# A relational graph layer with residual layernorm: pow two groups at a time, and the order of the pipeline redone

## The edit

Pow, variance and shift are made for two groups at once for groups 0 to 11, and for one group, or a half of the last, behind them. TensorE projects all four graphs of a group in a row (the last group in two halves), then transposes group g+2, then aggregates group g-1. VectorE measures a group one pass later than before. The bias is written to PSUM by ScalarE for every group but the first, where VectorE does it, in place of a TensorE product for groups 0 and 1; matmuls of ones open the banks and stand in for the warm-up transposes. x of group 0 is loaded by the scalar queue, the bias by the sync queue, and the other loads wait for W. Of the last three groups, ScalarE normalises all of group 13 and half of groups 14 and 15, VectorE the other halves. The loop of stores and loads in the sync queue, between the two pieces of it shown, stays as it was.

```diff
@@ -27,13 +26,12 @@
 AHEAD = 8
 MASKS = 4
 VALS = 3
-WARM_UP = 16
-FILLED = 2
+PAIRED = 12
 STEEP = 1024.0
 
-NORM_POOL = {LAST - 1: (), LAST: ()}
-NORM_ACT = {LAST - 1: (0, 1, 2, 3), LAST: ()}
-NORM_DVE = {LAST: (0, 1, 2, 3)}
+NORM_POOL = {LAST - 2: (), LAST - 1: (), LAST: ()}
+NORM_ACT = {LAST - 2: (0, 1, 2, 3), LAST - 1: (0, 1), LAST: (0, 1)}
+NORM_DVE = {LAST - 1: (2, 3), LAST: (2, 3)}
 
 
...
@@ -204,6 +203,16 @@
         def norm_dve(g):
             return NORM_DVE.get(g, ())
 
+        def unit(g, i=0):
+
+
+            return g // 2 + 1 if g < PAIRED else PAIRED // 2 + g - PAIRED + i + 1
+
+        def of_unit(tile, g, i=0):
+            if g < PAIRED:
+                return tile[:, g // 2 * 2:g // 2 * 2 + 2, :]
+            return tile[:, g:g + 1, span(parts(g)[i])]
+
         def through(of, g):
 
...
@@ -217,6 +226,8 @@
         @block.sync
         def _(sp):
             sp.dma_start(w_nat[:, 0, :], w_loop).then_inc(w_in, 16)
+            sp.dma_start(bias_f[:, 0, :], b_loop.partition_broadcast(128)).then_inc(bias_in, 16)
+            sp.dma_start(bias_f[:, 1, :], bg_loop.partition_broadcast(128)).then_inc(bias_in, 16)
 
             def load_x(g):
                 sp.dma_start(rows[:, g, :, :], x_g[g]).then_inc(x_in[g], 16)
@@ -227,7 +238,8 @@
             def store(g, graphs):
                 sp.dma_start(out_g[g, :, span(graphs), :], rows[:, g, span(graphs), :]).then_inc(stored, 16)
 
-            load_x(0)
+
+            sp.wait_ge(w_in, 16)
             for g in range(1, AHEAD):
                 load_x(g)
                 load_adj(g - 1)
@@ -243,7 +255,7 @@
                     load_adj(g + AHEAD - 1)
                 if g + AHEAD < GROUPS:
                     load_x(g + AHEAD)
-            sp.wait_ge(o_dve, through(norm_dve, LAST) + 1)
+            sp.wait_ge(o_dve, through(norm_dve, LAST))
             store(LAST, parts(LAST)[1])
             wait_all_stored(sp)
...
@@ -267,40 +279,37 @@
 
         @block.gpsimd
         def _(pool):
+            pool.memset(ones[:, :].bitcast(F32), 1.0).then_inc(ones_ready, 1)
             pool.memset(ident[:, :], 0.0).then_inc(ident_cleared, 1)
-            pool.memset(shares[:, :].bitcast(F32), 1.0 / HALF).then_inc(const_ready, 1)
-            pool.memset(minus_half[:, :], -0.5).then_inc(const_ready, 1)
+            pool.memset(minus_half[:, :, :], -0.5).then_inc(half_ready, 1)
...
-            pool.wait_ge(const_ready, 2)
-
-            def make_rstd(g):
-                for i, graphs in enumerate(parts(g)):
-                    pool.wait_ge(var_ready, upto(g, i))
-                    pool.tensor_tensor(rstd[:, g, span(graphs)], var_eps[:, g, span(graphs)],
-                                       minus_half[:, span(graphs)], ALU.pow).then_inc(rstd_ready, 1)
+            pool.wait_ge(half_ready, 1)
+
+            def make_rstd(g, i=0):
+                pool.wait_ge(var_ready, unit(g, i))
+                half = minus_half[:, 0:2, :] if g < PAIRED else minus_half[:, 0:1, span(parts(g)[i])]
+                pool.tensor_tensor(of_unit(rstd, g, i), of_unit(var_eps, g, i), half, ALU.pow)\
+                    .then_inc(rstd_ready, 1)
 
             def normalise(g):
-                if norm_pool(g):
-                    pool.wait_ge(shift_ready, g + 1)
-                    for b in norm_pool(g):
-                        ts = pool.tensor_scalar(rows[:, g, b, :], rows[:, g, b, :], rstd[:, g, b:b + 1],
-                                                shift[:, g, b:b + 1], ALU.mult, ALU.add)
-                    ts.then_inc(o_pool, 1)
-
-            for g in range(GROUPS):
-                if g >= 1:
-                    normalise(g - 1)
+                pool.wait_ge(shift_ready, unit(g))
+                for b in norm_pool(g):
+                    ts = pool.tensor_scalar(rows[:, g, b, :], rows[:, g, b, :], rstd[:, g, b:b + 1],
+                                            shift[:, g, b:b + 1], ALU.mult, ALU.add)
+                ts.then_inc(o_pool, 1)
+
+            for g in range(0, PAIRED, 2):
                 make_rstd(g)
+                normalise(g)
+                normalise(g + 1)
+            make_rstd(LAST - 3)
+            normalise(LAST - 3)
+            make_rstd(LAST - 2)
+            make_rstd(LAST - 1)
+            make_rstd(LAST, 0)
+            make_rstd(LAST, 1)
 
             wait_all_stored(pool)
             pool.wait_ge(general_ready, 1)
...
+            def ones_into(bank):
+                return pe.matmul(bank, ones[:, :], ones[:, :].unsqueeze(1).broadcast_to([128, 4, 128]),
+                                 start=True, stop=True)
+
+            def touch_banks():
+
+                for i in range(4):
+                    mm = ones_into(hg_ps[i // 2][:, i % 2 * 2:i % 2 * 2 + 2, :, :].rearrange("p b a d -> p (b a) d"))
+                mm.then_inc(banks_touched, 1)
+
+            def keep_busy(i, n):
                 for _ in range(n):
-                    pe.transpose(hg_ps[0][:, 0, 0, :], ident[:, :], ident[:, :])
+                    ones_into(xT_ps[i][:, :].rearrange("p (b d) -> p b d", b=4))
 
...
-            def project_hi(g, graphs, clear=False):
-                for b in graphs:
-                    for i, w in enumerate((wcat_hi, wcat_lo)):
+            def project_hi(g, i):
+                for b in parts(g)[i]:
+                    for w in (wcat_hi, wcat_lo):
                         pe.matmul(hg_ps[g % 2][:, b, :, :], xT_hi[:, g % 2, b * N:(b + 1) * N], w[:, :, :],
-                                  start=clear and b % 2 == 0 and i == 0, stop=True, skip_group_check=True)
-
-            def project_lo(g, graphs):
-                for b in graphs:
+                                  start=False, stop=True, skip_group_check=True)
+
+            def project_lo(g, i):
+                for b in parts(g)[i]:
                     mm = pe.matmul(hg_ps[g % 2][:, b, :, :], xT_lo[:, g % 2, b * N:(b + 1) * N], wcat_hi[:, :, :],
                                    start=False, stop=True, skip_group_check=True)
-                return mm
-
-            def project(g, graphs):
-                project_hi(g, graphs)
-                return project_lo(g, graphs)
+                mm.then_inc(hg_done, 1)
 
...
+            pe.wait_ge(ones_ready, 1)
+            touch_banks()
+            keep_busy(0, 1)
             pe.wait_ge(ident_ready, 1)
-            keep_busy(WARM_UP)
             pe.wait_ge(wg_in, 16)
             pe.transpose(sum_ps[1][:, 0, :], wg_nat[:, 0, :], ident[:, :]).then_inc(wgT_done, 1)
             pe.wait_ge(w_in, 16)
             pe.transpose(sum_ps[0][:, 0, :], w_nat[:, 0, :], ident[:, :]).then_inc(wT_done, 1)
+            keep_busy(0, 1)
             pe.wait_ge(wgT_copied, 1)
-            pe.matmul(hg_ps[1][:, 0, 0, :], w_nat[:, 0, :], wgT[:, 0, :], start=True, stop=True)\
+            pe.matmul(xT_ps[1][:, 0:128], w_nat[:, 0, :], wgT[:, 0, :], start=True, stop=True)\
                 .then_inc(wprod_done, 1)
+            keep_busy(0, 1)
             transpose_x(0)
 
-
             pe.wait_ge(wlo_ready, 2)
-            pe.wait_ge(hi_ready, 1)
-            project_hi(0, range(GB), clear=True)
-            pe.wait_ge(lo_ready, 1)
-            project_lo(0, range(GB))
-            pe.wait_ge(bias_step, 2)
-            add_bias(0, start=False).then_inc(hg_done, 1)
-            transpose_x(1)
-
-            for s in range(2, GROUPS + 2):
-                p = s - 1
-                if p < GROUPS:
-                    if p >= 2:
-
-                        pe.wait_ge(vals_ready, upto(p - 2))
-                    if p < FILLED:
-                        add_bias(p, start=True)
-                    else:
-
-                        pe.wait_ge(bias_filled, p - FILLED + 1)
-                    pe.wait_ge(hi_ready, p + 1)
-                    project_hi(p, range(0, 2))
-                    pe.wait_ge(lo_ready, p + 1)
-                    mm = project_lo(p, range(0, 2))
-                    if p == LAST:
-                        mm.then_inc(hg_done, 1)
-                if s < GROUPS:
-                    transpose_x(s)
-                if p < LAST:
-                    project(p, range(2, 3))
-                aggregate(s - 2)
-                if p < LAST:
-                    project(p, range(3, 4)).then_inc(hg_done, 1)
-                if p == LAST:
-                    project(p, range(2, 4)).then_inc(hg_done, 1)
+            keep_busy(1, 2)
+
+            for g in range(GROUPS):
+                pe.wait_ge(hi_ready, g + 1)
+
+                if g == 0:
+                    pe.wait_ge(first_filled, 2)
+                else:
+                    pe.wait_ge(bias_filled, g)
+                project_hi(g, 0)
+                if g == 0:
+                    transpose_x(1)
+                pe.wait_ge(lo_ready, g + 1)
+                project_lo(g, 0)
+                if g + 2 < GROUPS:
+                    transpose_x(g + 2)
+                if g >= 1:
+                    aggregate(g - 1)
+            project_hi(LAST, 1)
+            project_lo(LAST, 1)
```

(230 more changed lines are left out.)

## The computation

```python
def _direction(x, W, Wg, b, bg, adj, rel_ids):
    h = x @ W.T
    g = h @ Wg.T
    vals = (h[:, :, None, :] + b) * jax.nn.sigmoid(g[:, :, None, :] + bg)
    onehot = (adj[..., None] == rel_ids).astype(h.dtype)
    return jnp.einsum('bnmr,bmrd->bnd', onehot, vals)
...
out = _direction(node, W_fwd, Wg_fwd, b_fwd, bg_fwd, adj_mat, rels)
out = out + _direction(node, W_bwd, Wg_bwd, b_bwd, bg_bwd, adj_t, rels)
out = out + _direction(node, W_loop, Wg_loop, b_loop, bg_loop, adj_t, rel1)
return jax.nn.relu(out)
...
x = _layernorm(x + _L0_gnn_ref(x, nodemask, adj, ...), axis=-1)   # eps 1e-5, over the last axis
```

## Baseline

| what | value |
|---|---|
| time, median of 3 runs | 70.09 us (69.82 to 70.22) |
| the profiled execution's own time | 70.34 us |
| its span in the profile | 68.6 us |
| busy: TensorE, VectorE, ScalarE, GpSimd | 55.7, 50.4, 44.7, 43.0 us |
| DMA | 12.92 MB, mean 189 GB/s |
| chain that ended last | TensorE 72%, VectorE 12%, issue 4%, ScalarE 4%, GpSimd 4% of the span |

### Profiler output for the unedited kernel

How to read it: one execution, slowest core, us unless ns; L and a number is a source line. 1 busy time by engine, 2 the same in 40 slices (tenths; PEclk the granted TensorE clock), 3 DMA queues, 4 the chain that set the end, 5 groups by cost and what they waited for, 6 DMA issues and landing times.

```text
span 68.6 us, 1324 instructions
## 1 busy us (share of the span) xinstructions
PE 55.7 (81%) x409; PEld 50.7 (74%) x409; DVE 50.4 (74%) x124; ACT 44.7 (65%) x87; POOL 43.0 (63%) x83
## 2 busy tenths in 40 slices
PE   1998598999999999999999999999999959532100
PEld 1995495989899999898989889898989849320000
DVE  0003503389999999899998999998999985799520
ACT  0712437698988898979797797979796880206200
POOL 5000600000898989879798989898797989895300
PEclk9999999999999999999999999999999999995555
DMA  0659999999306997989877999989324150505190
GB/s 0 182 143 276 307 290 291 284 296 276 102 0 179 272 245 231 281 234 271 251 192 223 260 299 275 264 245 275 103 64 137 25 153 0 153 2 151 53 253 0
DMA packets 25942, 12.92 MB, mean 189 GB/s; under 512 B 848, under 2 KB 25936, under 8 KB 25936
## 3 DMA queue, kind: packets, MB, share of 16 engines
q1 hardware_dynamic: 25232, 12.52, 67.0%
q10 hardware_dynamic: 704, 0.33, 1.7%
HBM read 8.65 MB, written 4.19 MB: 187 GB/s over the span
## 4 chain that ended last, share of the span: by engine, by line
PE 72%; DVE 12%; issue 4%; ACT 4%; POOL 4%; DVEq 0%; ACTq 0%; POOLq 0%
PE hg_ps L345 22%; PE sum_ps L365 22%; PE hg_ps L350 10%; PE xT_ps L332 10%; PE hg_ps L324 5%; DVE stats L570 3%; DVE vals L557 3%; POOL rstd L289 3%; DVE rows L563 2%; ACT gate L480 2%; ACT xT_hi L473 2%; PE hg_ps L376 1%; DVE var_eps L577 1%; DVE rows L592 1%; PE hg_ps L337 1%
## 5 line engine op out<-in xcount | busy, mean ns | idle before, releaser
L296 POOL TENSOR_SCALAR rows<-rows,rstd,shift 128x128 f32<-128x128 f32 x56 | 24.5, 453 | 4.2 <-DVE shift L583 4.2
L289 POOL TENSOR_TENSOR rstd<-var_eps,minus_half 128x4 f32<-128x4 f32 (+1 forms) x17 | 16.6, 974 | 10.3 <-DVE var_eps L577 9.4
L345 PE MATMUL hg_ps<-wcat_hi,xT_hi 128*128 128x256 f32 x64 | 20.2, 328 | 1.1 <-ACT xT_hi L473 1.0
L365 PE MATMUL sum_ps<-vals,mask 128*128 128x128 f32 x124 | 17.4, 282 | 2.8 <-DVE vals L557 1.8
L365 PEld LDWEIGHTS sum_ps<-vals,mask 128*128 128x128 f32 x124 | 15.1, 191 | 4.8 <-ACT mask L488 3.5
L345 PE MATMUL hg_ps<-wcat_lo,xT_hi 128*128 128x256 f32 x64 | 17.2, 281 | 0.0
L350 PE MATMUL hg_ps<-wcat_hi,xT_lo 128*128 128x256 f32 x64 | 15.0, 282 | 0.0
L480 ACT ACTIVATE gate<-hg_ps 128x512 f32<-128x512 f32 (+1 forms) x17 | 9.7, 573 | 7.3 <-PE hg_ps L350 7.1
L504 ACT ACTIVATE hg_ps<-bias_f 128x1024 f32<-128x1024 f32 x14 | 14.4, 1026 | 0.0
L549 DVE TENSOR_TENSOR xT_lo<-xT_ps,xT_hi 128x512 fp32r<-128x512 f32 x16 | 11.0, 685 | 4.5 <-ACT xT_hi L473 4.5
L345 PEld LDWEIGHTS hg_ps<-wcat_hi,xT_hi 128*128 128x128 f32 x64 | 12.1, 190 | 2.5 <-DVE wcat_lo L542 1.0
(11 more groups left out here) (38 smaller groups left out, 24.4 us busy)
## 6 DMA issues: line engine op xcount, KB each, us to landing
rows<-in_x SPq DMA_DIRECT2D x16, 256.0 KB, 5.1
adj_sb<-in_adj SPq DMA_DIRECT2D x16, 256.0 KB, 4.7
out<-rows SPq DMA_DIRECT2D x15, 256.0 KB, 2.8
out<-rows ACTq DMA_DIRECT2D x1, 128.0 KB, 2.1
out<-rows SPq DMA_DIRECT2D x1, 128.0 KB, 2.4
w_nat<-in_L_gnn_W_loop SPq DMA_DIRECT2D x1, 64.0 KB, 2.0
wg_nat<-in_L_gnn_Wg_loop ACTq DMA_DIRECT2D x1, 64.0 KB, 2.1
bias_f<-in_L_gnn_b_loop ACTq DMA_DIRECT2D x1, 64.0 KB, 4.5
```

The lines of the kernel that those rows point to most:

```text
L289: pool.tensor_tensor(rstd[:, g, span(graphs)], var_eps[:, g, span(graphs)], minus_half[:, span(graphs)], ALU.pow).then_inc(rstd_ready, 1)
L296: ts = pool.tensor_scalar(rows[:, g, b, :], rows[:, g, b, :], rstd[:, g, b:b + 1], shift[:, g, b:b + 1], ALU.mult, ALU.add)
L345: pe.matmul(hg_ps[g % 2][:, b, :, :], xT_hi[:, g % 2, b * N:(b + 1) * N], w[:, :, :], start=clear and b % 2 == 0 and i == 0, stop=True, sk ...
L365: mm = pe.matmul(sums_of(g, graphs)[:, b - graphs[0], :], mask[:, g % MASKS, b, :], vals[:, g % VALS, b, :], start=True, stop=True)
```

## Timing with the edit

New time over old: 1.178, so slower.

| what | before | after |
|---|---|---|
| time, median | 70.16 us (69.82 to 71.59, 4 runs) | 83.65 us (82.05 to 85.50, 4 runs) |
| ratio after to before | | 1.178, 95% interval 1.161 to 1.194 |
| the profiled execution's own time, its span | 70.34, 68.6 us | 85.50, 83.3 us |

The change made the kernel 18% slower.

What follows compares the result with a forecast made beforehand. Before, TensorE's loop of gate, product and aggregation paced stages at 3.12 us; after, late x loads stall it. Stalls of some 11.8 us, less 4 us gain and about 2 us hidden, leave some 6 us more: 76.0 us, range 71.0 to 80.0.

Steps and rivals of the forecast that it cites:

- The cause: Sync queue: x of group g+8 is loaded behind the store of group g; store later, transposes earlier, so TensorE stalls.
- The gain of the change by itself: Stages: product out of the TensorE loop, pow, variance and shift paired; 0.25 to 0.3 us a stage, some 4 us.
- the sum of the stalls: TensorE waiting for late x: a first stall of 3.7 us plus 2.7 us three times, some 11.8 us.
- first stall: Ahead of aggregation 5, x of group 8 wanted at about 5.7 us, group 0 storable at about 5.1 us: 3.7 us.
- three turns of the loop: Later pairs: shift behind the late x's split, 8.4 us a pair instead of 5.7, so 2.7 us, three times.
- 2 us that the tail would hide: End of the kernel: about 2 us of the stalls hidden by the tail's own waits.
- The time of a load: Sync queue: x issued 0.98 us behind the store, landed 4.4 us later before; with fewer transfers 4.3 us in all.
- The way to the other side: Loads land 2.4 us after issue, first stages run slower, x nearly in time: 67.5 us; faster by over 0.5% given 0.10.

## Looking back

### Why the direction was right and the size was wrong

The cause was forecast as it came. The load of x for group g+8 is issued behind the store of group g. The change moves that store from 20.1 to 24.2 us for group 0, because statistics come a pass later and a shift waits for a second group, and it moves the transposes that want the load one group earlier. Before, 10.7 us lay between store and transposes, of which a load used about 5; after, TensorE was ready for the transposes 0.8 us behind the store's issue (29.41 less the wait of 4.47 is 24.94, against 24.16 us). It stood 12.2 us in four waits for x.

That this is the main cause is shown: with the loads eleven groups ahead instead of eight, and nothing else changed, the kernel took 67.1 us instead of 83.7, 4.5% less than the 70.3 us of the kernel before measured beside it. With the statistics alone put back into the pass of the sum, and the loads still eight ahead, it took 68.1 us (one run) and the waits fell to 3.0 us. So the later store is the larger part of what starves the transposes. That the new order costs the time whatever the loads do is refuted.

The gain of the change by itself was priced at 4 us, at 0.25 to 0.3 us a stage, and it was 3.8 us of span (64.8 against 68.6 us) once the loads came in time. That the two agree is partly luck. The aggregation of group 0 began 1.5 us earlier than in the kernel before (11.71 against 13.21 us) and that of group 13 6.5 us earlier (47.07 against 53.58 us), so that thirteen passes gained 5.0 us, more than was priced; from there to the end it took 17.7 us instead of 15.0, a loss of 2.7 us that the forecast did not have. A pass fell from 3.12 to 2.75 us, by more than the idle row of 0.13 us in the chain before: the eight aggregation passes behind that row stood at 1.13 us and stand at 0.89 us where nothing is waited for, so the chain had counted another 0.24 us of the stop as work (0.13 + 0.24 = 0.37 = 3.12 - 2.75). In the timeline before, the weight loads of those passes are idle for 0.31 us.

The step that failed is the sum of the stalls. The forecast had a first stall of 3.7 us and then three turns of the loop at 8.4 us where two passes should take 5.7, so 2.7 us each: 11.8 us, less the 4 us of gain and 2 us that the tail would hide, which gave 76.0 us with 80.0 as the upper end. In the profiled execution the stretch from the transposes of group 7 to those of group 15 took 40.8 us (22.03 to 62.87), where eight passes of 2.75 us take 22.0: 18.8 us, 7.0 us more than the forecast. That the waits alone came to 12.2 us, close to 11.8, is chance: the turns were longer than forecast, and slow passes filled a part of them. The terms:

- The time of a load was put too low, the largest error. From the store's issue to the transposes that use the load behind it, 4.3 us were assumed and 5.25, 5.83, 5.24 and 4.83 us were measured. The x load had landed 4.4 us after its issue before the change; I marked that down to about 3.3 us because fewer transfers would be about, and it took 3.75 to 4.22 us in the chain after. The store, adj and x of one group are issued together, and there the mark-down had no row behind it. This made the first stall 4.47 us instead of 3.7, and 3.0 us of the 4.0 us by which the three turns (10.26, 9.67 and 9.25 us) exceed 8.4 us each; the other 1.0 us lies between the transposes and the next store.
- The half clock was left out. Behind the first wait TensorE was granted 0.50 (1.2 GHz), and the four passes that follow a wait took 4.17, 4.17, 4.41 and 4.28 us instead of 2.75, with TensorE busy in all of each. Counted on TensorE, the loss in that stretch is 12.2 us of waits and 6.5 us in the passes behind them, nearly all of it in these four (6.0 us). The Trainium skill, page "TensorE: Matmul & The Clock Gate", section "HAM oscillation — how this bites in real kernels", describes a kernel in which the wait for DMA in each round of a loop makes every next round begin at the half rate. The trace agrees for the waits of 4.47, 3.19 and 2.60 us, with 0.50, 0.50 and 0.51 behind them, and behind the wait of 1.94 us the clock was 0.86 at first and 0.50 from 60 us on; behind the waits of 1.63 us and less, with the statistics put back, the clock stayed at 1.00, and with the loads nine groups ahead it did so behind 2.63 us too.
- Nothing was hidden in the tail, where 2 us had been taken off. From the transposes of group 15 to the end it took 20.4 us with the waits and 20.5 us without them.

So the 7.0 us are 4.0 us of longer turns, 0.9 us at the first stall, 1.5 us in the pass behind the last wait (4.28 against 2.75 us), and 0.6 us because two passes without a wait take 5.5 us and not 5.7. The 18.8 us less the 3.8 us that the change gains are 15.0 us; the profiled execution lost 14.7 us (83.3 against 68.6 us), and the 0.3 us between them are small shifts of the first groups and the tail. The waits and the slow passes are not two independent costs, as far as the chain tells (no run kept the waits and took the slow clock away): the ring of store, load, transposes and shift sets the time of a turn, and a pass at full clock would mostly have ended in a longer wait. Only the transposes stand in the ring themselves, 1.11 us instead of 0.60 behind the first three waits, and no load follows the pass behind the last wait, so that its 1.5 us are lost outright.

The way to the other side that was named, loads that land early enough and a kernel at 67.5 us, needed loads 2.4 us after issue; none in that ring was faster than 3.75 us.

### What to carry to other kernels

Where loads are issued in one queue behind stores, the distance of the loads is part of the pipeline: any change that makes results come later or wants inputs earlier uses it up, and has to be counted against the time from the store's issue to the landing of the load behind it (here 5 us). Once it is used up, each turn takes as long as the ring from store to load to the next store (here 9.25 to 10.26 us for two groups that take 5.5 us without a wait), and it starts at the first load that is not in the initial batch, here group 8. Before a change of order is dropped as slow, look whether TensorE waits for DMA while the DMA traffic drops to 0: then the loads are asked for too late, and one constant may decide between a loss of 18% and a gain of 4.5%.

### What was not expected of the hardware

Pow on GpSimd grows by less than the number of its elements: 1.01 us for four elements per partition and 1.64 us for eight, so that a pair of groups saves 0.38 us (2 x 1.01 - 1.64) beside one wait of 0.30 us for the shift.

A wait of TensorE can be followed by a fall of its clock, and the length of the wait alone does not tell when. With the loads eight ahead, 4.47 us of idleness were followed by a pass 1.42 us longer than the others (4.17 against 2.75 us), and 2.60 us by a granted clock of 0.51 and a pass of 4.41 us; with the loads nine ahead the clock stayed at 1.00 behind 2.63 us.
